# First routing block: the shared expert's products two quads ahead of the turned weights, and the division of the weights on ScalarE

### Which function is being tuned?

```python
shared = jax.nn.silu(x @ sg_w.T) * (x @ su_w.T) @ sd_w.T
logits = x @ gate_w.T
scores = jax.nn.sigmoid(logits) + gate_bias
group_scores = scores.reshape(T, G, E // G).max(axis=-1)
_, sel_groups = lax.top_k(group_scores, TG)
...
topk_w, topk_i = lax.top_k(masked_scores, K)
topk_w = topk_w / (topk_w.sum(axis=-1, keepdims=True) + 1e-08)
comb = jnp.zeros((T, E), x.dtype).at[jnp.arange(T)[:, None], topk_i].add(topk_w)
...
return (shared + routed).reshape(B, S, H)
```

### What was edited?

TensorE makes the gate and up products of quads 0 and 1 ahead of its loop. In iteration q it makes those of quad q + 2, turns the weights of quad q, and makes the down product of quad q - 1 (before: products of q, turn of q, down product of q - 2); the loop has one iteration less. The division of a quad's weights, one instruction of 128x256 elements on GpSimd, becomes four activations on ScalarE of 128x64 elements, each scaled by a column of the reciprocals, just ahead of the copy to the stage. The second routing block has an empty step in that place, before and after.

```diff
                         if shared is not None:
                             shared.gpsimd(pool, t - 5)
-                        pool_last(pool, t - 5)
...
                     def stage_comb(q):
+                        act_last(act, q)
                         act.wait_ge(s_ct, q + 1)
                         act.activation(stage[q][:], turned_comb[q % 2], ACT.Copy).then_inc(s_cc, 1)
...
                     if shared is not None:
                         pe.wait_ge(s_scored, NQ)
-                    for q in range(NQ + 2):
+                        shared.tensor_first(pe, 0, s_xt)
+                        shared.tensor_first(pe, 1, s_xt)
+                    for q in range(NQ + 1):
                         if shared is not None:
-                            shared.tensor_first(pe, q, s_xt)
+                            shared.tensor_first(pe, q + 2, s_xt)
                         if q < NQ:
                             turn_comb(q)
                         if shared is not None:
-                            shared.tensor_second(pe, q - 2)
+                            shared.tensor_second(pe, q - 1)
...
-            def pool_last(pool, k):
-
-                if 0 <= k < NQ:
-                    pool.wait_ge(s_rc, k + 1)
-                    pool.tensor_tensor(cw[k][:], cw[k][:], ssum[:, k, :].unsqueeze(2).broadcast_to([P, 4, E0]),
-                                       ALU.mult).then_inc(s_cb, 1)
+            def act_last(act, q):
+
+                act.wait_ge(s_rc, q + 1)
+                for j in range(4):
+                    i = act.activation(cw[q][:, j, :], cw[q][:, j, :], ACT.Copy, scale=ssum[:, q, j:j + 1])
+                i.then_inc(s_cb, 1)
```

More of the change, by code:

```diff
@@ L1170, in settle @@
             with nc.Block() as block:
-                dve_scores, act_scores, pool_scores, pool_last, pool_setup, s_scored = scores(logits, s_logit, s_cb)
+                dve_scores, act_scores, pool_scores, act_last, pool_setup, s_scored = scores(logits, s_logit, s_cb)
                 @block.sync
@@ L1442, in pool_setup @@
                 pad_top(pool, ms, E0, E0 + 2, s_pad)
-            return dve_scores, act_scores, pool_scores, pool_last, pool_setup, s_sig
+            return dve_scores, act_scores, pool_scores, act_last, pool_setup, s_sig
         sh_gate = [sb(f"sh_gate{i}", [P, 512], ctx=own) for i in range(2)]
@@ L2200, in pool_setup @@
                 pad_top(pool, pr, E1, E1 + 6, s_epad)
-            return dve_scores, act_scores, pool_scores, pool_last, pool_setup, s_lg
+            return dve_scores, act_scores, pool_scores, act_last, pool_setup, s_lg
         settle("e_route", own, XC, None, small["g2"], XT, e_combD, s_stored, small["d_router"], E1, ew, e_scores, weights)
```

### Where does the old version spend its time?

One profiled execution on the slowest core, in us unless ns is written; L12 is line 12 of the kernel. 1 busy time (PEld: TensorE's weight loads), 2 busy tenths in 40 slices (PEclk: granted clock), 3 DMA queues, 4 the chain that ended last, 5 costly groups with the idle time before them and its releaser, 6 DMA issues. The chain is left out here.

```text
span 2102.6 us, 40361 instructions
## 1 busy us (share of the span) xinstructions
PE 1826.8 (87%) x12276; PEld 1464.6 (70%) x12306; DVE 1511.3 (72%) x3109; ACT 1105.8 (53%) x2832; POOL 1185.1 (56%) x1251
## 2 busy tenths in 40 slices
PE   3678776599999999995999999998778886799998
PEld 3355544388888888874999999997534444588886
DVE  5698868277777878777666666665767876687876
ACT  2366633355555555552656565654445665655554
POOL 4666626377767777655333333333767773777764
PEclk9699965699999999995999999999869997699999
DMA  5111100255554655420000000000000000122222
GB/s 123 43 45 40 41 20 8 47 154 144 145 146 131 141 144 144 128 77 3 5 3 4 3 4 4 3 4 1 1 1 2 0 0 16 54 64 80 79 65 70
DMA packets 99991, 114.77 MB, mean 55 GB/s; under 512 B 18448, under 2 KB 55504, under 8 KB 99888
## 3 DMA queue, kind: packets, MB, share of 16 engines
q1 hardware_dynamic: 96960, 112.14, 20.6%
q10 hardware_dynamic: 2928, 1.39, 0.3%
HBM read 101.82 MB, written 3.28 MB: 50 GB/s over the span
## 5 line engine op out<-in xcount | busy, mean ns | idle before, releaser
L76 POOL TENSOR_TENSOR b_moe_hid_low<-b_moe_hid,b_moe_hid_high 128x512 fp32r<-128x512 f32 x256 | 331.7, 1296 | 172.6 <-ACT b_moe_hid_high L1027 171.0
L1033 ACT ACTIVATE bank<-bank 128x512 f32<-128x512 f32 x384 | 223.5, 582 | 341.9 <-PE bank L83 341.9
L1737 POOL TENSOR_TENSOR c_prob<-c_prob,c_recip 128x480 f32<-128x480 f32 x128 | 126.3, 987 | 307.2 <-DVE c_recip L1888 307.2
L1058 DVE TENSOR_TENSOR b_moe_gu<-bank,XC 128x512 f32<-128x512 f32 x256 | 176.7, 690 | 139.1 <-PE bank L83 101.6
L1846 ACT ACTIVATE c_prob<-bank,c_shift 128x120 f32<-128x120 f32 x512 | 177.9, 360 | 182.2 <-DVE c_shift L1880 182.2
L76 POOL TENSOR_TENSOR e_moe_hid_low<-e_moe_hid,e_moe_hid_high 128x512 fp32r<-128x512 f32 x128 | 165.8, 1296 | 83.9 <-ACT e_moe_hid_high L1027 82.3
L71 DVE CAST c_ts_high<-bank 128x480 fp32r<-128x480 f32 x128 | 84.9, 663 | 165.4 <-PE bank L1768 165.4
L1063 DVE TENSOR_TENSOR b_moe_hid<-bank,b_moe_gu 128x512 f32<-128x512 f32 x256 | 176.9, 691 | 8.7
L1027 ACT ACTIVATE b_moe_hid_high<-b_moe_hid 128x512 fp32r<-128x512 f32 x256 | 159.7, 624 | 10.9 <-DVE b_moe_hid L1063 10.2
L1768 PE MATMUL bank<-c_cs,mT 96*128 96x120 f32 x1024 | 138.2, 279 | 6.0 <-POOL c_wvp_low L76 4.8
L1768 PEld LDWEIGHTS bank<-c_cs,mT 96*128 96x128 f32 x1024 | 132.6, 196 | 14.2 <-POOL c_wvp_low L76 5.2
(11 more groups left out here) (373 smaller groups left out, 5574.6 us busy)
## 6 DMA issues: line engine op xcount, KB each, us to landing
XC<-b_comb SPq DMA_DIRECT2D x256, 256.0 KB, 4.5
XC<-e_comb SPq DMA_DIRECT2D x64, 256.0 KB, 3.2
X<-in_x SPq DMA_DIRECT2D x4, 512.0 KB, 9.1
a_att_qs_high<-XC SPq DMA_DIRECT2D x32, 64.0 KB, 1.8
a_att_qs_low<-a_Q_low SPq DMA_DIRECT2D x32, 64.0 KB, 1.9
a_att_ks_high<-a_K_high SPq DMA_DIRECT2D x32, 64.0 KB, 1.9
a_att_ks_low<-a_K_low SPq DMA_DIRECT2D x32, 64.0 KB, 1.9
b_moe_w_gate<-in_b_wgT SPq DMA_DIRECT2D x8, 256.0 KB, 2.9
```

The source lines that it names most:

```text
L76: return eng.tensor_tensor(low.bitcast(F32R), x, high, ALU.subtract)
L1033: act.activation(gate_b[j % 4][:], gate_b[j % 4][:], ACT.Silu).then_inc(s_silu, 1)
L1058: dve.tensor_tensor(gu[j % 2][:], up_b[j % 2][:], comb[j // 2][:, (j % 2) // share, :], ALU.mult).then_inc(s_gu, 1)
L1737: pool.tensor_tensor(prob[k][:], prob[k][:], recip[:, k, :].unsqueeze(2).broadcast_to([P, HG, NKV]), ALU.mult).then_inc(s_norm, 1)
```

### How fast was the old version?

| what | value |
|---|---|
| time, median of 3 runs | 2101.76 us (2100.92 to 2103.46) |
| profiled execution, its own time | 2104.45 us |
| profiled execution, span | 2102.6 us |
| TensorE busy (matmul) | 1826.8 us, 87% |
| VectorE busy | 1511.3 us, 72% |
| GpSimd busy | 1185.1 us, 56% |
| ScalarE busy | 1105.8 us, 53% |
| mean granted clock of TensorE | 0.919 |

### Did it help?

Change in run time: -0.95%.

| | time, median of four runs | ratio to before |
|---|---|---|
| kernel before | 2101.45 us (2100.92 to 2103.46) | |
| changed kernel | 2082.22 us (2078.42 to 2084.31) | 0.9905, 95% interval 0.9888 to 0.9922 |

The changed kernel is 2101.45 - 2082.22 = 19.2 us faster.

The account below looks back on a forecast made before the run. A ring at 8.83 us per quad bound the block; afterwards VectorE's routing would, at 6.04. Last turn 403.88 to 381.3 us, less 0.5 for a longer end, gives 22 us off: 2080 us, range 2075 to 2087.

Parts of the forecast that it names:

- The limit before: Weights' path before the change: no engine's work binds, but a ring at 8.83 us per quad; VectorE's routing runs ahead.
- the ring: Products on TensorE, SiLU and copy on ScalarE, hidden product, low part and scaling on GpSimd: 8.83 us between weight turns.
- The limit after: Same block after the change: VectorE's routing, at 6.04 us per quad, sets the end.
- the ring left: What stays between turns after the change: SiLU, copies, products, turn and handovers, some 5.5 us by estimate.
- VectorE's 6.04 us per quad: Routing's pace on VectorE, from its first sum at 336.8 us to its last at 379.1, over seven quads.
- 2.7 us for the gate and up products: TensorE's products between two turns, counted in the some 5.5 us expected after the change.
- VectorE's chain: Routing on VectorE, its old times kept: last sum starts at 379.1 us, last reciprocal ends near 379.95.
- TensorE's last turn of weights: Last turn in the block, forecast near 381.3 us instead of 403.88.
- GpSimd's denser work: Could stretch VectorE's steps (426 ns median, 1034 at most) by a microsecond or two.
- four divisions: 64-column divisions of a quad's weights on ScalarE, estimated at 0.25 us each, 1.0 us per quad.
- from the last turn to the first expert product: End of the block: 6.0 us before, left about equal, perhaps 0.5 longer.
- The way to a slower kernel: ScalarE, in order, chains both loops: 8.83 us stays, divisions add 1.0 us per quad, 2110 us; chance of slower 0.02.

### Why was the prediction right, and which term was mis-sized?

**Main cause.** The kernel became 19.2 us faster (2101.45 to 2082.22 us, ratio 0.9905, interval 0.9888 to 0.9922) because the weights of a quad no longer wait for a ring through three engines: products on TensorE (gate, up and an earlier quad's down product), SiLU and copy on ScalarE, hidden product, low part and division on GpSimd, the turn on TensorE. Quads came out of that ring every 7.7 to 9.0 us, the last after 8.83; now the last four come every 5.5 to 6.5 us, at the pace of VectorE's routing. The block from the last logits to the first expert product shrank from 76.35 to 56.42 us.

**The limit before: right.** It was forecast that the ring, not VectorE, sets the pace. With VectorE's choice of groups left out (the weights are then others, the work behind them the same), the kernel before took 2099.10 us against 2099.76 of the kernel before beside it (ratio 0.9999, interval 0.9989 to 1.0008), though VectorE was through 13 us earlier, counted from the last logits. The forecast called the ring one through four engines; the steps that it lists lie on three, TensorE, ScalarE and GpSimd.

**The limit after: right, but the ring left was taken too long.** It was forecast that the ring falls to some 5.5 us and VectorE's 6.04 us per quad takes over. In the trace after, ScalarE's division waits for VectorE's reciprocal in the last quads (2.54, 2.51 and 1.30 us of idle time). With the same steps of VectorE left out, the changed kernel fell to 2071.33 us (0.9856 of the kernel before, interval 0.9839 to 0.9873), and its block from 56.42 to 47.61 us. In that kernel VectorE ended ahead of the turns again, and the last turns came 3.8 to 4.1 us apart, so what is left of the ring is shorter than the forecast 5.5 us. The forecast counted 2.7 us for the gate and up products in it. In that kernel they took 1.5 us, with a granted clock of 1.0 (2.4 GHz) at the time, and ran beside ScalarE's hidden part and divisions, which took 1.6. The miss did no harm, as the ring only had to stay below VectorE's pace.

**The gain: 22 us forecast, 19.2 measured.** The mis-sized term is VectorE's chain, taken at its old length. TensorE's last turn of weights was forecast for 381.3 us on the clock of the trace before. It came at 382.16 in a trace whose last logits start 333.53 - 331.86 = 1.67 us earlier, so at 383.83 on that clock, 2.5 us late. From the first to the last reciprocal VectorE took 379.8 - 337.4 = 42.4 us before and 380.8 - 335.8 = 45.0 us after. The forecast put this stretch, by GpSimd's denser work, at a microsecond or two and left it out of the sum; it was 2.6 us. Its other terms held: four divisions 1.06 us for an estimate of 1.0, and from the last turn to the first expert product 388.28 - 382.16 = 6.12 us for a forecast of 6.0 to 6.5. With the last turn before at 403.88 us and 6.0 us from there to the first expert product, the measured terms give (403.88 - 383.83) - (6.12 - 6.00) = 19.93 us, the block's own gain; the step from there to 19.2 lies within the interval of the whole times.

**Where the stretch comes from.** VectorE's timeline of the changed kernel, in one of the quads in which ScalarE waits for it (its masked product, the sum and the addition):

```profile
366.26 1.40 DVE L1420 SCALAR_TENSOR_TENSOR b_cw<-b_mr,b_ms 128x256 f32<-128x256 f32 x1
367.69 0.42 DVE L1421 TENSOR_REDUCE b_ssum<-b_cw 128x4 f32<-128x256 f32 x1
368.14 0.68 DVE L1422 TENSOR_SCALAR b_ssum<-b_ssum 128x4 f32<-128x4 f32 x1
```

GpSimd's timeline at the same time (the hidden product and its low part):

```profile
366.09 1.28 POOL L1479 TENSOR_TENSOR sh_up<-sh_up,sh_gate 128x512 f32<-128x512 f32 x1 [3.79 <-ACT sh_up L1514]
367.33 1.47 POOL L76 TENSOR_TENSOR sh_hid_low<-sh_up,sh_hid_high 128x512 fp32r<-128x512 f32 x1
```

The masked product of VectorE, 0.42 us where undisturbed, ends 0.29 us after GpSimd's product (366.26 + 1.40 against 366.09 + 1.28). The addition behind it, 0.17 us where undisturbed, ends with GpSimd's low part at 368.8. The reduction between them has its usual 0.42 us although GpSimd is busy. Together the two waits cost about 1.5 us in this quad.

Such waits were there before as well. Counting what VectorE's steps with two tensors and the addition took beyond their shortest durations, from the first to the last reciprocal, they cost 7.4 us before and 10.1 us after, and that difference covers the stretch: the masked product and the addition lost more, the comparison that makes the group mask and the product that applies it lost less. In both traces each of these longer steps began while a GpSimd instruction was running, and those of 128x256 elements ended 0.27 to 0.29 us behind one. So, by an estimate from the 7.4 us over seven quads, about 1 us of the 6.04 us per quad that were forecast as VectorE's pace was already waiting for GpSimd.

Denser work of GpSimd alone doesn't explain the stretch. With TensorE's new order alone GpSimd was busy for 29.3 of the 42.5 us between the first and the last reciprocal, against 27.3 of 45.0 us with both parts and 23.3 of 42.4 before, and the chain kept its length; with the division on ScalarE alone it took 41.9 us. It matters which instructions meet. No run took GpSimd's instructions away, so this rests on the traces alone, one of each kernel.

The Trainium skill (GPSIMD Engine Reference, Key points) says that GpSimd shares its SBUF interfaces with VectorE, and that the contention is with VectorE instructions in a two-port mode or with two SBUF inputs. The trace agrees as far as it can show it: the instruction with two tensors as input took 1.40 us, the reduction with one 0.42. The addition has one tensor as input and waited too; no run here shows in which mode it ran.

**What the prediction didn't separate.** It took both parts of the change together. TensorE's new order alone, with the division left on GpSimd, took 2081.79 us (0.9917, interval 0.9901 to 0.9934) and shortened the block by 17.49 us. The division on ScalarE alone took 2087.34 us (0.9931, interval 0.9914 to 0.9948) and shortened it by 14.54 us. Both together shortened it by 19.93 us: each shortens the same ring, and VectorE's routing is the floor that both together reach; with either part alone VectorE was through 6 to 9 us ahead of the last turn. By whole times the changed kernel can't be told from the one with the order alone, as their intervals overlap; in the block the division gives 2.4 us more, in one trace of each.

**The way to a slower kernel: didn't occur.** It was that ScalarE, working in order, keeps the ring at 8.83 us and pays 1.0 us of divisions per quad on top. ScalarE did stand in its list before the divisions, up to 2.54 us, but what it waited for was VectorE's reciprocal, and the last turns came 5.5 to 6.5 us apart.

### What carries over to other kernels?

Where one repetition after another shows nearly the same idle time on an engine (here 4.3 to 4.5 us on TensorE before each of the last six turns), follow the releasers round until they come back, add the ring up, and look for work that needs none of its results and can be done earlier; here an edit of TensorE's order alone gave 18.0 us. Then take the next slower chain, from its first and last start, as the floor, and look which of its steps wait for a neighbour: that part moves when the neighbour's instructions move, here from 42.4 us to 42.5 and 41.9 with either part of the change and 45.0 with both. Two cures for one ring don't add: of 17.49 and 14.54 us alone, 19.93 us were left together.

### What was not expected of the hardware?

VectorE and GpSimd fell into step. VectorE's reciprocal releases the division, that the turn and the stage copy, and these the next quad's SiLU, so that GpSimd's hidden product comes at the same place of VectorE's chain in the last four quads. In three of them it began 0.17 to 0.51 us ahead of VectorE's masked product, which took 1.07 to 1.40 us; in the last quad the masked product began 0.09 us ahead of it and kept 0.43 us. Over all quads the median of the masked product rose from 426 to 776 ns, and that of the addition behind the sum from 169 to 660 ns.

TensorE's clock in the block rose as well. The windows of the two kernels over the block, from TensorE's first shared product on (window, us, then busy us and instructions of PE, PEld, DVE, ACT and POOL, the granted clock, DMA share, GB/s), before:

```profile
337.50:409.90 72.40, 35.48 (x89) 23.94 (x89) 39.80 (x246) 22.94 (x44) 33.75 (x32) 0.61 0.06 15
```

and after:

```profile
335.80:388.30 52.50, 30.98 (x89) 19.69 (x89) 42.58 (x246) 30.22 (x76) 29.75 (x24) 0.73 0.09 20
```

The mean granted clock, over stretches at both of TensorE's levels (1.2 and 2.4 GHz), went from 0.61 to 0.73, with TensorE busy for 30.98 of 52.50 us where it had been for 35.48 of 72.40; the number of its instructions, 89, is the same. TensorE still waits before each of the last four turns, so the clock does not set the pace of these turns.
